# Graph attention and gated experts joined in one unrolled stage, with wider source transposes and payload casts on ScalarE

**Profiler page.** One profiled execution on the slowest core, in us unless ns is written; L12 is line 12 of the kernel. 1 busy time (PEld: TensorE's weight loads), 2 busy tenths in 40 slices (PEclk: granted clock), 3 DMA queues, 4 the chain that ended last, 5 costly groups with the idle time before them and its releaser, 6 DMA issues. The chain is left out here.

```text
span 2874.2 us, 36696 instructions
## 1 busy us (share of the span) xinstructions
PE 2426.2 (84%) x9539; PEld 1287.4 (45%) x9539; DVE 2218.2 (77%) x4018; ACT 452.4 (16%) x714; POOL 1044.7 (36%) x1027
## 2 busy tenths in 40 slices
PE   4699899999989999999999999455666556669999
PEld 3233334444434344655655667422233223346666
DVE  7799999998989997776776777467788778873333
ACT  3000000000000000000000000023333223333332
POOL 4100000000000005777777774277777777500000
PEclk9799999999999999999999999755555555579999
DMA  5899999999999999888888887411111111111111
GB/s 122 214 255 275 261 256 269 275 290 271 292 250 273 266 279 258 207 202 207 211 206 196 217 201 159 99 25 39 32 32 32 32 42 32 7 45 46 53 44 46
DMA packets 872031, 468.26 MB, mean 163 GB/s; under 512 B 83233, under 2 KB 863601, under 8 KB 871362
## 3 DMA queue, kind: packets, MB, share of 16 engines
q1 hardware_dynamic: 434146, 241.47, 34.3%
q10 hardware_dynamic: 406432, 216.32, 29.1%
q0 software_dynamic: 31296, 8.92, 3.3%
HBM read 449.33 MB, written 17.20 MB: 162 GB/s over the span
## 5 line engine op out<-in xcount | busy, mean ns | idle before, releaser
L764 PE MATMUL acc<-turned,h_items 128*128 128x512 f32 (+1 forms) x3120 | 1389.3, 595 | 76.6 <-DVE turned L986 75.7
L764 PEld LDWEIGHTS acc<-turned,h_items 128*128 128x128 f32 x3120 | 581.8, 193 | 771.6 <-issue 584.5
L986 DVE STREAM_TRANSPOSE turned<-raw 128x2048 f32<-128x2048 f32 (+3 forms) x360 | 876.7, 2435 | 53.5 <-DMA raw<-in_adj_dram 37.7
L679 POOL DMA_INDIRECT edge_lists<-pay,slot x480 | 495.1, 1031 | 1038.5 <-DVEq L346 873.0
L1184 POOL DMA_INDIRECT gath<-node_table,source_now x480 | 490.2, 1021 | 157.5 <-issue 140.1
L1434 DVE CUSTOM_DVE_ANT_0 junk<-as_rows,maskT 128x384 bf16<-128x384 f32 x640 | 312.8, 553 | 22.8 <-PE as_rows L1224 21.1
L1224 PE MATMUL as_rows<-asT,part_sel 12*128 12x384 bf16 x640 | 259.9, 506 | 13.2 <-DVE mx L1434 13.2
L1202 PE MATMUL turned_ps<-identb,as_cut 128*12 128x128 bf16 x480 | 61.1, 308 | 231.0 <-DVE as_cut L1339 208.9
L952 DVE TENSOR_TENSOR hot_lane<-lane_bf,iota_lane 128x1024 bf16<-128x1024 bf16 x184 | 123.9, 674 | 168.2 <-PE hist_ps L726 167.8
L1698 DVE SCALAR_TENSOR_TENSOR x1u<-experts,gate_now,x1u 128x128 f32<-128x128 f32 x316 | 110.6, 351 | 182.4 <-PE experts L1589 174.0
L726 PEld LDWEIGHTS hist_ps<-hot_blk,hot_lane 128*128 128x128 bf16 x1472 | 212.2, 146 | 64.4 <-issue 55.6
(11 more groups left out here) (259 smaller groups left out, 1662.0 us busy)
## 6 DMA issues: line engine op xcount, KB each, us to landing
raw<-in_adj_dram SPq DMA_DIRECT2D x456, 256.0 KB
raw<-in_adj_dram ACTq DMA_DIRECT2D x456, 256.0 KB
raw<-in_adj_dram ACTq DMA_DIRECT2D x228, 320.0 KB
raw<-in_adj_dram SPq DMA_DIRECT2D x228, 320.0 KB
lane_bc<-edge_lanes SPq DMA_DIRECT2D x20, 768.0 KB, 4.1
edge_lists<-pay,slot POOLq DMA_INDIRECT x480
gath<-node_table,source_now POOLq DMA_INDIRECT x480
x_rows<-x ACTq DMA_DIRECT2D x20, 256.0 KB
```

Source lines behind the costliest of these rows:

```text
L679: nc.gpsimd.indirect_dma_start(lists, bass.IndirectOffsetOnAxis(ap=slot[:, j:j + 1], axis=0), pay[:, j:j + 1], None, bounds_check=NBLK * C ...
L764: mm = nc.tensor.matmul(acc[par][:, 0:cols], h_items[:, COFF[c] + b, :], t[:, 0:cols // 32, b, :], start=False, stop=False, skip_group_che ...
L986: v.transpose(turned[:, c % NT, 0:n].rearrange("p (g w) -> p g w", g=groups), span[:, 0:groups, piece * nb * 32:(piece + 1) * nb * 32]).th ...
```

**Timings so far.**

- median of 3 runs: 2878.41 us (2878.17 to 2881.36)
- the profiled execution: 2877.14 us, span 2874.2 us
- first gather of the attention stage starts: 1844.82 us into the span
- the last DMA that the gates wait for, at the start of the third stage: 2535.16 us
- busy share, whole span: TensorE 84%, VectorE 77%, ScalarE 16%, GpSimd 36%
- granted TensorE clock, 1845 to 2535 us: 0.50
- granted TensorE clock, 2535 to 2874 us: 0.97

**Task.**

```python
x = x + relu(adj @ (item_feat @ W_item.T + b_item) + (layernorm(x) @ W_user.T + b_user))
y = layernorm(x)                                   # 10000 rows of 128
h = (y @ W_gat).reshape(M, HEADS, NUM_EXPERTS)     # 4 heads x 4 experts
src, dst = edges and one loop for each row         # 524288 random edges, indices clamped
e = leaky_relu(a_src[src] + a_dst[dst], 0.2)
ee = exp(e - segment_max(e, dst)[dst])
agg = segment_sum(h[src] * ee, dst) / (segment_sum(ee, dst) + 1e-16) + b_gat
scores = (layernorm(agg) * ln_gamma + ln_beta).reshape(M, HEADS, NUM_EXPERTS).mean(1)
topk_s, topk_i = top_k(scores, 2);  w = softmax(topk_s)
for ei in range(4):
    g = where(topk_i == ei, w, 0).sum(-1)
    out += g * (gelu(y @ W1[ei] + b1[ei]) @ W2[ei] + b2[ei])
x = x + out
```

**Change tried.** The second and third stages become one, without a loop in the program: 23 bodies, where body i does the attention of slot i, the weights, the payload and the first expert layer of slot i-1, and the second layer with the accumulation of slot i-3. The gates are computed for eight blocks in every second body. The sources are turned as three tiles of 96 columns. The three casts of the payload move to ScalarE, `held` and its copy are gone since four gather buffers are kept, and one PSUM bank each is left for the two expert layers. The spread of the maxima accumulates its three parts in PSUM, where VectorE read and added them before.

```diff
+NG = 4
+NX = 4
+PAIR = 2
+GB = PAIR * UB
+LAG = 3
+NHB = 3
+NAS = HEADS
+LAST_BLOCKS = -(-LAST_ROWS // P)
+LAST = NB - 1 + LAG
...
-    as_cut = tsb("as_cut", [P, UT, PARTS, HEADS], BF16)
-    asT = tsb("asT", [PARTS * HEADS, UT * P], BF16)
-    maskT = tsb("maskT", [P, UT, P], BF16)
+    as_cut = tsb("as_cut", [P, TRI, NTRI, PARTS, HEADS], BF16)
+    asT = tsb("asT", [ROWS_AS, 2, TRI * P], BF16)
+    maskT = tsb("maskT", [P, 2, UT, P], BF16)
...
+    as_ps = [two.enter_context(nc.psum_tensor(f"as_rows{k}", [P, TRI * P], F32)) for k in range(NAS)]
+    AMC = UT * 2 * HEADS
+    both_ps = two.enter_context(nc.psum_tensor("am_rows_and_sums", [P, AMC + UB * PARTS * ND], F32))
+    am_ps = both_ps[:, 0:AMC].rearrange("p (t c) -> p t c", t=UT)
+    agg_ps = both_ps[:, AMC:AMC + UB * PARTS * ND].rearrange("p (b a c) -> p b a c", b=UB, a=PARTS)
     turn_ps = two.enter_context(nc.psum_tensor("turned_ps", [P, TP8 * P], BF16))
-    agg_ps = two.enter_context(nc.psum_tensor("agg", [P, UB, PARTS, ND], F32))
+    hid_ps = two.enter_context(nc.psum_tensor("hid", [P, BATCH], F32))
+    out_ps = two.enter_context(nc.psum_tensor("experts", [P, EXP, D], F32))
...
+        for i in range(NB):
+            if i >= NG:
+                pool.wait_ge(s_paye, i - NG + 1)
             for t in range(UT):
+                n = i * UT + t
                 nc.gpsimd.indirect_dma_start(
+                    gath[:, i % NG, t, :], None, table,
+                    bass.IndirectOffsetOnAxis(ap=source[:, n:n + 1], axis=0),
+                    bounds_check=N - 1, oob_is_err=False).then_inc(s_gath[i % NG], 16)
...
+        def turn_as(i):
+            pe.wait_ge(s_ast, i + 1)
+            if i >= 1:
+                pe.wait_ge(s_htc, i * NTP)
+            for k in range(TRI):
+                mm = nc.tensor.transpose(turn_ps[0:ROWS_AS, k * P:(k + 1) * P],
+                                         as_cut[:, k, :, :, :].rearrange("p u a h -> p (u a h)"), identb[:, :])
+            mm.then_inc(s_tp, 1)
...
+        def spread_as(i, tri, heads):
+            pe.wait_ge(s_tpc, i + 1)
+            for h in heads:
+                n = i * MX + tri * HEADS + h
+                if n >= NAS:
+                    pe.wait_ge(s_mx, n - NAS + 1)
+                nc.tensor.matmul(as_ps[h][:, :], part_sel[:, tri, h, :], asT[:, i % 2, :],
                                  start=True, stop=True).then_inc(s_as, 1)
...
+        def layer1(i, f):
+            n = i * NF + f
+            if f == 0:
+                pe.wait_ge(s_y2[i % 2], (i // 2 + 1) * 16)
+            if n >= 1:
+                pe.wait_ge(s_gelu, n)
+            e, k = divmod(f, HALVES)
+            nc.tensor.matmul(hid_ps[:, 0:cols_of(i)], w1_sb[:, e, k * P:(k + 1) * P], yTu[:, i % 2, 0:cols_of(i)],
+                             start=True, stop=True).then_inc(s_hid, 1)
+        def layer2(i, b, experts):
+            n = i * UB + b
+            if experts[0] == 0:
+                if b == 0:
+                    pe.wait_ge(s_gelu, (i + 1) * NF)
+                if n >= 1:
+                    pe.wait_ge(s_comb, n)
+                nc.tensor.matmul(out_ps[:, :, :], onesb[:, :], b2_parts[:, :], start=True, stop=False,
+                                 skip_group_check=True)
+            for e in experts:
+                for k in range(HALVES):
+                    mm = nc.tensor.matmul(out_ps[:, e, :], hidden[:, i % NHB, e * HALVES + k, b * P:(b + 1) * P],
+                                          w2_sb[:, e, k, :], start=False, stop=(k == HALVES - 1),
+                                          skip_group_check=True)
+            if experts[-1] == EXP - 1:
+                mm.then_inc(s_ex, 1)
+        def body(i):
+            j, mine = i - LAG, i - 1
+            blocks = blocks_of(j) if j >= 0 else 0
+            now, ahead, behind = i < NB, i + 1 < NB, 1 <= i <= NB
+            front, back = (0, 1), (2, 3)
+            def second(b, experts):
+                if b < blocks:
+                    layer2(j, b, experts)
+            def first(f):
+                if behind:
+                    layer1(mine, f)
+            def rows(tri, heads):
+                if now:
+                    spread_as(i, tri, heads)
+            def turn_now(k):
+                if now:
+                    turn_hot(i, k)
+            rows(0, (0, 1, 2, 3))
+            if behind:
+                spread_am(i - 1)
+            first(0)
+            rows(1, (0,))
+            turn_now(0)
+            rows(1, (1, 2))
+            first(1)
+            rows(1, (3,))
+            rows(2, (0,))
+            turn_now(1)
+            rows(2, (1, 2))
+            first(2)
+            rows(2, (3,))
+            rows(3, (0,))
+            turn_now(2)
+            rows(3, (1, 2))
+            first(3)
+            rows(3, (3,))
+            second(0, front)
+            rows(4, (0,))
+            second(0, back)
+            rows(4, (1, 2))
+            first(4)
+            rows(4, (3,))
+            rows(5, (0,))
+            if behind:
+                gather_sum(i - 1)
+            rows(5, (1, 2))
+            second(1, front)
+            rows(5, (3,))
+            second(1, back)
+            rows(6, (0,))
+            first(5)
+            rows(6, (1, 2))
+            second(2, front)
+            rows(6, (3,))
+            if ahead:
+                turn_as(i + 1)
+            rows(7, (0,))
+            first(6)
+            rows(7, (1, 2))
+            second(2, back)
+            rows(7, (3,))
+            first(7)
+            second(3, front)
+            second(3, back)
+        pe.wait_ge(s_w1, 32)
+        turn_as(0)
+        for i in range(LAST + 1):
+            if i == LAG:
+                pe.wait_ge(s_w2, 16)
+                pe.wait_ge(s_b2m, 16 * PARTS)
+            body(i)
...
+        def cut(i, k):
+            if k == 0:
+                act.wait_ge(s_paye, i + 1)
+                if i >= 1:
+                    act.wait_ge(s_agg, i)
+            else:
+                act.wait_ge(s_res, i * 2 + k)
+            nc.scalar.activation(pay_cut[:, :, k, :], (pay_e if k == 0 else pay_res)[:, :, :], ACT.Copy
+                                 ).then_inc(s_cut, 1)
...
+            if group is not None:
+                deviation(group)
+            if behind:
+                weights(i - 1)
+            if group is not None:
+                gates(group)
+            activate(0)
+            copied(0)
+            activate(1)
+            copied(1)
+            activate(2)
+            copied(2)
+            parted(0)
+            activate(3)
+            parted(1)
+            parted(2)
+            activate(4)
+            masked(0)
+            activate(5)
+            masked(1)
+            if ahead:
+                copy_turned(i + 1)
+            activate(6)
+            activate(7)
+            masked(2)
...
+        def logits(i):
+            dve.wait_ge(s_ame, i + 1)
+            lg = logit[:, 0:UT, :]
+            link(v.tensor_tensor(lg, gath[:, i % NG, :, HE:HE + HEADS], am_ps[:, :, 0:HEADS], ALU.add))
+            leaky(lg)
+            v.tensor_tensor(lg, lg, am_ps[:, :, HEADS:2 * HEADS], ALU.subtract).then_inc(s_log, 1)
...
+        def residue(i, k):
+            dve.wait_ge(s_cut, i * PARTS + k)
+            v.tensor_tensor(pay_res[:, :, :], (pay_e if k == 1 else pay_res)[:, :, :], pay_cut[:, :, k - 1, :],
+                            ALU.subtract).then_inc(s_res, 1)
...
+        def gate_variance(g):
+            mine, a = nd[:, g % 2, :, :, :].rearrange("p s b c -> p (s b) c"), agg16[:, :, :]
+            link(v.tensor_scalar(inv[:, :, :], mine[:, :, HE:ND], 1e-16, None, ALU.add))
+            link(v.reciprocal(inv[:, :, :], inv[:, :, :]))
+            link(v.tensor_tensor(a.rearrange(h4, h=HEADS), mine[:, :, 0:HE].rearrange(h4, h=HEADS),
+                                 inv[:, :, :].unsqueeze(3).broadcast_to([P, GB, HEADS, EXP]), ALU.mult))
+            link(v.tensor_tensor(a, a, row(bg), ALU.add))
+            link(v.tensor_reduce(col[:, 0, :], a, AX_X, ALU.add))
+            link(v.scalar_tensor_tensor(out=a, in0=wide(col[:, 0, :]), scalar=-1.0 / HE, in1=a,
+                                        op0=ALU.mult, op1=ALU.add))
+            link(v.tensor_tensor(sq16[:, :, :], a, a, ALU.mult))
+            link(v.tensor_reduce(col[:, 1, :], sq16[:, :, :], AX_X, ALU.add))
+            v.tensor_scalar(col[:, 2, :], col[:, 1, :], 1.0 / HE, LN_EPS, ALU.mult, ALU.add).then_inc(s_sq, 1)
+        def gate_ranks(g):
+            a = agg16[:, :, :]
+            dve.wait_ge(s_sqd, g + 1)
+            link(v.reciprocal(col[:, 3, :], col[:, 3, :]))
+            link(v.tensor_tensor(a, a, wide(col[:, 3, :]), ALU.mult))
+            link(v.tensor_tensor(a, a, row(gamma), ALU.mult))
+            link(v.tensor_tensor(a, a, row(beta), ALU.add))
+            link(v.tensor_reduce(score[:, :, :], a.rearrange("p b (h k) -> p b k h", h=HEADS), AX_X, ALU.add))
```

(180 more changed lines are left out.)

587 lines of the change are left out of this document (171 added, 416 removed).

**Predicted.** The prediction took VectorE to bound the joined slots at 35 us: from 1845 us, 33 for first gathers, 95 for three slots, 595 for seventeen and 55 for the drain end at 2623; forecast 2625 us, range 2550 to 2740.

**Effect.** The kernel now needs 5.2% less time.

The changed kernel takes 2727.99 us (median of 4 runs, 2726.01 to 2734.24); the kernel before took 2878.29 us beside it. The ratio is 0.9481, with a 95% interval from 0.9463 to 0.9499. The profiled execution took 2727.74 us, its span is 2725.9 us.

The account below looks back on a forecast made before the run.

Parts of the forecast that it names:

- The experts go under the gathers: Joined stage: gathers take 32.4 us a slot in attention; the experts, about 16 us a slot on TensorE, fill its idle time.
- VectorE sets the slot with 32 us of work: Joined slot: VectorE's 25.6 us, less 0.9 and 1.3, plus 5.6 for accumulations and 3 for gates, makes 32 us.
- the 25 to 33: TensorE's work in a joined slot at full clock, in us: experts' 16 plus part of attention's; under VectorE.
- With waits ... I take 35: Joined slot: waits on the single expert banks and ScalarE's casts lift VectorE's 32 us to 35; seventeen slots take 595 us.
- the sum: From 1845 us: 33 first gathers, 95 for three gather-bound slots, 595 for seventeen slots, 55 drain; ends at 2623 us.
- The opening and the drain: Joined stage's ends: 33 us first gathers, three gather-bound slots at 31.5 us, and three draining bodies, 55 us.
- The clock: Joined stage: TensorE staying at 0.50 would bind at 49 us a slot, end near 2890 us; chance of slower 0.05.

**Why the prediction was right.**

The forecast of a clear gain held: 2625 us with a range of 2550 to 2740, and the time is 2728, near the upper end. The gain is 150 us where 253 were forecast. The direction and the mechanism were right; the waits in a slot, the first slot and the drain were sized too small, all to the same side.

**The experts go under the gathers: right, and the main cause.** The prediction said that GpSimd's gathers set the attention at 32.4 us a slot (a slot is four blocks of 128 rows) and leave TensorE idle time for the experts. The 150 us are won because most of the experts' work now runs in that time. With the experts left out of the joined stage the kernel took 2561.5 us in one run (span 2559.4), with gathers back to back and a slot of 32.2 us. The experts thus add 166.5 us there, where their own stage, with its loads and gates, had taken 339. Of the 166.5 us, 115 are 17 slots that take 38.95 us instead of 32.2, and 57 a longer drain (76.3 us against 18.9), less 6 at the start. The attention frame itself ends 24 us later than the attention of before (2559.4 against 2535.2), as it now holds the gates, starts 4 us later and drains. That gives 339.0 - 166.5 - 24.2 = 148.3 us, the difference of the spans.

**VectorE sets the slot with 32 us of work: the work right, the rest argued.** The trace of the changed kernel has VectorE busy for 32.3 us of a slot, and TensorE for 30.8, in the 25 to 33 that the prediction gave it. With the three payload casts put back on VectorE, 1.3 us a slot, the kernel took 2743.89 us, 16 us more and 1.1 us a slot. So the move of the casts to ScalarE is worth 16 us of the 150. That the slot grew by nearly what VectorE was given fits the step, but VectorE is busy for 83% of the slot only, and what fills the rest is the next step.

**"With waits ... I take 35": the step that was off.** The prediction put 3 us of waits a slot on top of VectorE's work, for the single expert banks and ScalarE's casts. They were 6.6, and the slot 38.95 us; over 17 slots that is 67 us more than the sum had. Half of the 67 us is one chain. TensorE may not start a first-layer product before the gelu of the last one has left the single bank. That gelu stands on ScalarE behind the exponential of the attention weights, which waits for VectorE's logits, and behind a table load of 1.28 us; the row spreads stand behind the product. With the first gelu put ahead of the exponential, and all work kept, the kernel took 2692.47 us, 35 us less, ratio to before 0.9354 (0.9339 to 0.937). With copies in place of the exponentials and the square root, so without table loads between the gelus and with values that are not the reference's, it took 2693.12. With both it took 2675.4, 53 us less than the change, and a slot of 35.8 us, near the assumed 35. The prediction had named the single banks, but had not followed the order of ScalarE's queue, where the table loads and the wait for the logits stand ahead of the gelu.

On these loads the Trainium skill, in "ScalarE activation tables: per-element evaluation and per-set limits", section "What a function is on this engine", says that two functions of different sets lie one load of 1283 ns apart. The trace agrees: 13 loads ahead of the gelu took 1283 ns on average, and in the slot at 2187 us 1.31 us lie between the end of the exponential and the start of the gelu.

ScalarE's casts, the other wait that the prediction named, are there too. TensorE waits 2.2 us a slot for the last cast before the payload sums, with row spreads behind the sums. It waits as long with the casts put back on VectorE (27.4 us in 500, against 27.8), so this wait does not hang on which engine casts. No run took it away, and what it costs is not shown.

**The opening and the drain: too small by 35 us.** The third slot ended at 1987 us where the sum had 1973. Of these 14 us, 4 are a later start of the gathers and 9 the first slot, which ended 74 us after the first gather where the sum had 64.5; the next two took 32.3 us each, for 31.5. The drain, the three bodies after the last maxima, took 76 us for the 55 assumed. TensorE waits 5.8 us in it for the accumulation that needs the last gates. In the last 40 us TensorE and VectorE take turns on the one experts bank, 4.7 to 5.9 us a block, the longest wholly at half clock (products of 3.78 us and then accumulations of 1.51 us), where a block in the stage of before took 4.0 with its share of the first layer:

```profile
2686.65 0.60 PE L1329 MATMUL experts<-b_parts,onesb 3*128 3x512 bf16 x1 [5.80 <-DVE x1u L1681]
2687.18 3.78 PE L1333 MATMUL experts<-w_sb,hidden 128*128 128x128 f32 x16
2692.57 0.60 PE L1329 MATMUL experts<-b_parts,onesb 3*128 3x512 bf16 x1 [1.60 <-DVE x1u L1681]
```

With the 67 us of the slots these make up 102 us of the 103 between the 2623 us of the sum and the span of 2726.

**The clock: right in direction.** The prediction took the strongest way to a slower time to be a clock that stays at 0.50, and thought that slots of 36 to 40 us would follow where it changes between its levels. The granted clock rose to 0.82 over the joined stage while maxima were taken, against 0.50 in the attention of before. A slot of 38.95 us lies in that span of 36 to 40. In a slot with gates, at 2229 us, a product after a wait of 5.09 us ran at half clock, 2.07 us against 1.02 later in the slot. The Trainium skill, in "TensorE: Matmul & The Clock Gate", section "Part 1: The HAM clock gate", has two states, 1.2 GHz when idle and 2.4 GHz after sustained work. The trace agrees with both levels and with the fall: the granted clock was 1.00 in 2222 to 2224 us, 0.50 in 2226 to 2228 us, in the wait, and 1.00 again in 2236 to 2238 us. How much of the 38.95 us is owed to the lower level was not separated, and the clock moves with the waits: with the gelu put ahead it was 0.89 in 2000 to 2500 us, against 0.85. With half of the second expert layer left out, 4 us of products a slot, the kernel took 2695.81 us and the slot fell by 1.4 us only, while the clock of the stretch went from 0.85 to 0.81. So TensorE's load alone doesn't set the slot, but it isn't free either.

Several parts of the change were not tried alone: the wide turns of the sources, the maxima's three parts accumulated in PSUM, the four gather buffers. The trace has the turns at 4 us of TensorE in 500 us, where before they took 37 in 400. The attention of before was bound by gathers, so there they could have brought little; in the joined stage they leave room for the experts. That is argued, not shown.

**What to carry to other kernels.**

Two stages that are bound by different engines are worth joining: what is gained is, in the main, the shorter stage less what the slots grow by and less the longer drain. Busy times give only the least that a slot can take. Here they said 32 us, as long as the gathers alone, and the slot took 38.95; the growth over 17 slots, 115 us, was the larger part of what the experts still cost. Follow each single-buffered hand-over through the order of every queue in it. A short operation behind another engine's wait, and behind a table load, holds all that stands behind its consumer; its place in the queue was worth 35 us here. Count the drain with its own hand-overs and its own clock.

**What the runs showed of the hardware.**

- A switch of table between an exponential and a gelu on ScalarE cost 1.31 us from end to start, the load of 1283 ns and almost nothing more.
- An indirect gather of 128 rows held GpSimd for 1.02 to 1.04 us on average, with about 0.30 us before the next, from a loop (1.02) and from a written-out program (1.03, and 1.04 with the experts left out). So leaving the loop gained it next to nothing: 24 gathers took 32.4 us before and 32.2 with the experts left out.
- TensorE's granted clock was 0.50 in 2100 to 2300 us before, with TensorE 63% busy, and 0.89 in the same stretch after, with it 79% busy. With the experts left out it was 0.55 in 2000 to 2500 us, with TensorE 57% busy.
- Within one slot the granted clock went from 1.00 to 0.50 while TensorE waited 5.09 us without a product, and a first-layer product then took 2.07 us instead of 1.02.
